# Inverse norms of q and k written to a bank of their own, and the layer input shifted by DMA and split four tiles at a time

## The diff under test

- The input of a local layer is shifted by DMA into the buffer that the feed-forward part also uses, a group of four tiles at a time (stage in_shift). TensorE transposes the four tiles into one bank, ScalarE and VectorE each split that bank in one instruction, into hT_hi and hT_lo of four tiles with one buffer per lane.
- A shift is five DMAs. The row that crosses from one group to the next goes through a small tile, carry; the shift of the feed-forward part, four DMAs before, is made in the same way and no longer waits for the norm of the group before.
- The inverse norms go to a bank that the schedule picks for ScalarE (inv), and k's bank is free once the rotary products are read.
- The output projection wo writes into the bank oT that its own input was read from, not into a bank y.
- Costs and biases of the scheduler have new values, so the order of stages on all engines is another.

```diff
+    def layer_input(self, s, f, age):
+        add = self.add
+        m = f * GROUP
+        source = [("i_norm", s, f) if layer_of(m) == 0 else ("ff_add", s, f - GROUPS)]
+        add("in_shift", s, f, "SP", 350, source, age)
+        add("xT", s, f, "PE", 440, [("in_shift", s, f)] + [(j, s, m - 1) if m else None for j in "qkv"], age, ["xT"])
+        add("hi", s, f, "ACT", 490, [("xT", s, f)], age)
+        add("lo", s, f, "DVE", 610, [("hi", s, f)], age)
...
-        add("xT", s, m, "PE", 115, [("i_norm", s, g) if layer_of(m) == 0 else ("ff_add", s, g - GROUPS),
-                                       lane("q", lane2), lane("k", lane2), lane("v", lane2)], age, ["xT"])
-        add("hi", s, m, "ACT", 370, [("xT", s, m)], age)
-        add("lo", s, m, "DVE", 480, [("hi", s, m)], age)
-        add("q", s, m, "PE", 705, [("lo", s, m), of("tk", two), of("tq", two), of("sums", two)], age, ["q"])
-        add("k", s, m, "PE", 705, [("lo", s, m), of("tk", two), of("tq", two), of("sums", two), ("q", s, m)], age, ["k"])
-        add("v", s, m, "PE", 705, [("lo", s, m), lane("mix", lane3)], age, ["v"])
+        add("q", s, m, "PE", 705, [("lo", s, g), of("tk", two), of("tq", two), of("sums", two)], age, ["q"])
+        add("k", s, m, "PE", 705, [("lo", s, g), of("tk", two), of("tq", two), of("sums", two), ("q", s, m)], age, ["k"])
+        add("v", s, m, "PE", 705, [("lo", s, g), lane("mix", lane3)], age, ["v"])
...
-        add("inv_out", s, m, "ACT", 110, [("inv", s, m), ("rope_k", s, m)], age)
+        add("inv_out", s, m, "ACT", 110, [("inv", s, m), of("roped", two)], age, ["inv"])
...
-        add("wo", s, m, "PE", 910, [("oT", s, m)], age, ["y"])
+        add("mix", s, m, "PE", 1130, [("pT1", s, m), ("v_shift", s, m), of("wo", two)], age, ["oT"])
+        add("oT", s, m, OT_ENGINE, 490, [("mix", s, m)], age)
+        add("wo", s, m, "PE", 895, [("oT", s, m)], age)
...
-TURN_TABLE = 3
+TURN_TABLE = 3.5
-BIAS = {"add_k": 1.5, "add_q": 2.5, "attend": -3.75, "down": 3.5, "exp0": 1.5, "exp1": 0.5, "ffT": -1.5,
...
+BIAS = {"add_q": 1.25, "attend": -3.75, "down": 3.5, "exp0": 1, "exp1": 0.5, "ffT": -3.5, "ff_add": 0.5,
...
-DRAINED_BY = {"xT": "lo", "q": "rope_q", "k": "roped", "v": "v_out", "tq": "qT", "tk": "kT", "s0": "exp0", "s1": "exp1",
-              "p0": "pT0", "p1": "pT1", "oT": "oT", "y": "attend", "ffT": "nT_lo", "gate0": "gelu0", "gate1": "gelu1",
+DRAINED_BY = {"xT": "lo", "q": "rope_q", "k": "rope_k", "inv": "roped", "v": "v_out", "tq": "qT", "tk": "kT", "s0": "exp0", "s1": "exp1",
+              "p0": "pT0", "p1": "pT1", "oT": "attend", "ffT": "nT_lo", "gate0": "gelu0", "gate1": "gelu1",
...
-        self.hT_hi = own("hT_hi", [P, H_SLOTS * P + 1], mybir.dt.float32r)
-        self.hT_lo = own("hT_lo", [P, H_SLOTS * P + 1], mybir.dt.float32r)
+        self.hT_hi = own("hT_hi", [P, GROUP * P], mybir.dt.float32r)
+        self.hT_lo = own("hT_lo", [P, GROUP * P], mybir.dt.float32r)
...
+            def shift_tokens(q, f, carried, signals):
+
+                g = f % GROUPS
+                a = g * GROUP
+                signal = signals[g]
+                up, src = q.shifted[:, a:a + GROUP, 64:128], q.y[:, a:a + GROUP, 64:128]
+                sp.dma_start(q.shifted[:, a:a + GROUP, 0:64], q.y[:, a:a + GROUP, 0:64]).then_inc(signal, 16)
+                sp.dma_start(up[16:128, :, :], src[15:127, :, :]).then_inc(signal, 16)
+                sp.dma_start(up[1:16, :, :], src[0:15, :, :]).then_inc(signal, 16)
+                sp.dma_start(up[0:1, 1:GROUP, :], src[127:128, 0:GROUP - 1, :]).then_inc(signal, 16)
+                if g == 0:
+                    if f:
+                        sp.wait_ge(signals[1], SHIFTS * 16 * (f // GROUPS))
+                    sp.dma_start(carried, src[127:128, GROUP - 1, :]).then_inc(signal, 16)
+                else:
+                    sp.wait_ge(signals[0], SHIFTS * 16 * (f // GROUPS + 1))
+                    sp.dma_start(up[0:1, 0, :], carried).then_inc(signal, 16)
...
+                if stage == "in_shift":
+                    if m * GROUP // TILES % LAYERS == 0:
+                        sp.wait_ge(input_norm.normed_ready, NO["input", s, m] + 1)
+                    else:
+                        sp.wait_ge(ff_added, NO["ff", s, m - GROUPS] + 1)
+                    shift_tokens(q, m, carry[s:s + 1, :], q.in_shifted)
                 if stage == "ff_shift":
                     sp.wait_ge(attended, NO["local", s, GROUP * m + GROUP - 1] + 1)
-                    if m:
-                        sp.wait_ge(ff_norm.normed_ready, NO["ff", s, m - 1] + 1)
-                    up, src = q.shifted[:, :, 64:128], q.y[:, :, 64:128]
-                    sp.dma_start(q.shifted[:, a:a + GROUP, 0:64], q.y[:, a:a + GROUP, 0:64]).then_inc(q.y_shifted[g], 16)
-                    sp.dma_start(up[16:128, a:a + GROUP, :], src[15:127, a:a + GROUP, :]).then_inc(q.y_shifted[g], 16)
-                    sp.dma_start(up[1:16, a:a + GROUP, :], src[0:15, a:a + GROUP, :]).then_inc(q.y_shifted[g], 16)
-                    last = min(GROUP, TILES - 1 - a)
-                    sp.dma_start(up[0:1, a + 1:a + 1 + last, :], src[127:128, a:a + last, :]).then_inc(q.y_shifted[g], 16)
+                    shift_tokens(q, m, carry[LANES + s:LANES + s + 1, :], q.y_shifted)
...
-                    if lay == 0:
-                        pe.wait_ge(input_norm.normed_ready, NO["input", s, m // GROUP] + 1)
-                    else:
-                        pe.wait_ge(ff_added, NO["ff", s, m // GROUP - GROUPS] + 1)
+                    pe.wait_ge(q.in_shifted[m % GROUPS], SHIFTS * 16 * (m // GROUPS + 1))
                     b = take_bank(pe, "xT", s, m)
-                    filled(pe.transpose(b[:, 0:P], q.y[:, t, :], ident[:, :]), "xT", s, m)
+                    for i in range(GROUP):
+                        mm = pe.transpose(b[:, i * P:(i + 1) * P], q.shifted[:, m % GROUPS * GROUP + i, :], ident[:, :])
+                    filled(mm, "xT", s, m)
...
-                    at = m % H_SLOTS * P
+                    at = m % GROUP * P
...
-                    b = take_bank(pe, "y", s, m)
+                    b = bank("oT", s, m)
                     for c in range(PAIRS):
                         mm = pe.matmul(b[:, 0:D], oT[:, k % RING, c, :], wo[:, lay, c, :], start=(c == 0), stop=(c == PAIRS - 1))
-                    filled(mm, "y", s, m)
+                    mm.then_inc(wo_ready, 1)
...
-                    ins = act.activation(q.hT_hi[0:64, at:at + P], b[0:64, 0:P], ACT.Copy)
-                    if t < TILES - 1 and m % H_SLOTS < H_SLOTS - 1:
-                        ins = act.activation(q.hT_hi[64:128, at + 1:at + P + 1], b[64:128, 0:P], ACT.Copy)
-                    else:
-                        ins = act.activation(q.hT_hi[64:128, at + 1:at + P], b[64:128, 0:P - 1], ACT.Copy)
-                        nxt = (m + 1) % H_SLOTS * P
-                        before = b[64:128, P - 1:P] if t < TILES - 1 else zero_col[64:128, :]
-                        ins = act.activation(q.hT_hi[64:128, nxt:nxt + 1], before, ACT.Copy)
-                    ins.then_inc(hi_ready, 1)
+                    act.activation(q.hT_hi[:, :], b[:, :], ACT.Copy).then_inc(hi_ready, 1)
...
-                    act.wait_ge(products_k, k + 1)
                     act.wait_ge(inv_norm_ready, k + 1)
-                    act.activation(bank("k", s, m)[:, 0:2 * HEADS], inv_norm[:, k % RING, :], ACT.Copy).then_inc(inv_in_bank, 1)
+                    b = take_bank(act, "inv", s, m)
+                    filled(act.activation(b[:, 0:2 * HEADS], inv_norm[:, k % RING, :], ACT.Copy), "inv", s, m)
...
-                    b = bank("xT", s, m)
-                    at = m % H_SLOTS * P
-                    dve.wait_ge(hi_ready, k + 1)
-                    dve.tensor_tensor(q.hT_lo[0:64, at:at + P], b[0:64, 0:P], q.hT_hi[0:64, at:at + P].bitcast(fp32), ALU.subtract)
-                    if t < TILES - 1 and m % H_SLOTS < H_SLOTS - 1:
-                        ins = dve.tensor_tensor(q.hT_lo[64:128, at + 1:at + P + 1], b[64:128, 0:P],
-                                                q.hT_hi[64:128, at + 1:at + P + 1].bitcast(fp32), ALU.subtract)
-                    else:
-                        dve.tensor_tensor(q.hT_lo[64:128, at + 1:at + P], b[64:128, 0:P - 1],
-                                          q.hT_hi[64:128, at + 1:at + P].bitcast(fp32), ALU.subtract)
-                        nxt = (m + 1) % H_SLOTS * P
-                        before = b[64:128, P - 1:P] if t < TILES - 1 else zero_col[64:128, :]
-                        ins = dve.tensor_tensor(q.hT_lo[64:128, nxt:nxt + 1], before,
-                                                q.hT_hi[64:128, nxt:nxt + 1].bitcast(fp32), ALU.subtract)
-                    ins.then_inc(lo_ready, 1)
+                    dve.wait_ge(hi_ready, NO["in", s, m] + 1)
+                    dve.tensor_tensor(q.hT_lo[:, :], bank("xT", s, m)[:, :], q.hT_hi[:, :].bitcast(fp32),
```

(91 more changed lines are left out.)

1 line of the change is left out of this document (removed).

## The program it belongs to

```python
x = x + 0.5 * _L0_ffn_ref(_layernorm(x), ...)      # two layers, below
x = x + _L0_attn_ref(_layernorm(x), W_qkv)         # one head of 128, causal
x = x + 0.5 * _L0_ffn_ref(_layernorm(x), ...)

def _layer(x, wqkv, qs, ksc, wo, lg, lb, w1, b1, w2, b2):
    h = shift_token(x)         # columns 64 to 127 come from the token before
    q, k, v = split(h @ wqkv)  # 8 heads of 64
    q = l2norm(q) * qs
    k = l2norm(k) * ksc
    q, k = rotary_xpos(q, k)
    o = local_attention(q, k, v)       # windows of 64, each sees the one before
    x = x + o @ wo
    h = layernorm(shift_token(x)) * lg + lb
    a, g = split(h @ w1 + b1)
    return x + (a * gelu(g)) @ w2 + b2
```

## The kernel as it stood

| | us |
|---|---|
| median of three executions | 1535.06 (1532.64 to 1536.25) |
| the profiled execution, its time | 1533.16 |
| its span | 1531.4 |
| TensorE busy in it | 1369.2 (89%) |
| VectorE busy | 1249.3 (82%) |
| ScalarE busy | 1227.3 (80%) |
| GpSimd busy | 1043.3 (68%) |
| chain that ended last, by engine | TensorE 31%, VectorE 26%, ScalarE 20%, GpSimd 9%, issue 6%, SyncE's queue 4%, DMA 4% |

### One profiled run, no edit

How to read it: one execution, slowest core, us unless ns; L and a number is a source line. 1 busy time by engine, 2 the same in 40 slices (tenths; PEclk the granted TensorE clock), 3 DMA queues, 4 the chain that set the end, 5 groups by cost and what they waited for, 6 DMA issues and landing times.

```text
span 1531.4 us, 41083 instructions
## 1 busy us (share of the span) xinstructions
PE 1369.2 (89%) x15240; PEld 1119.7 (73%) x15240; DVE 1249.3 (82%) x2664; ACT 1227.3 (80%) x3896; POOL 1043.3 (68%) x768
## 2 busy tenths in 40 slices
PE   2798899999999999899989898999989999998985
PEld 2587777777877777777777776877777777777864
DVE  5887888879887988789778788978997888878682
ACT  2789888877887788788877888887778878998873
POOL 2887688846654777687766778765667558868471
PEclk9999999999999999999999999999999999999998
DMA  5111101101010101112111121100111111111111
GB/s 186 29 36 26 43 22 29 33 22 25 23 30 22 35 22 36 49 30 56 37 29 39 26 57 29 36 19 22 29 25 29 22 29 29 40 32 26 36 29 28
DMA packets 68594, 53.78 MB, mean 35 GB/s; under 512 B 39216, under 2 KB 51888, under 8 KB 68400
## 3 DMA queue, kind: packets, MB, share of 16 engines
q1 hardware_dynamic: 67536, 50.05, 13.7%
q10 hardware_dynamic: 864, 1.12, 0.2%
HBM read 9.20 MB, written 2.10 MB: 7 GB/s over the span
## 4 chain that ended last, share of the span: by engine, by line
PE 31%; DVE 26%; ACT 20%; POOL 9%; issue 6%; SPq 4%; DMA 4%; POOLq 0%; DVEq 0%; ACTq 0%
ACT probs L875 7%; PE bank L763 4%; POOL inv_norm L1146 3%; DMA shifted<-y 3%; DVE norm L1024 3%; DVE rope_a L1032 3%; PE bank L687 3%; DVE rope_a L1017 3%; DVE rope_b L1019 3%; PE bank L737 3%; PE bank L728 2%; POOL rope_a L1138 2%; PE bank L706 2%; DVE neg_max L1038 2%; ACT pT L882 2%
## 5 line engine op out<-in xcount | busy, mean ns | idle before, releaser
L875 ACT ACTIVATE probs<-bank,neg_max 128x128 f32<-128x128 f32 x1024 | 365.8, 387 | 40.2 <-DVE neg_max L1038 38.5
L1138 POOL TENSOR_TENSOR rope_a<-rope_a,rope_b 128x512 f32<-128x512 f32 x256 | 326.0, 1280 | 100.9 <-DVE rope_b L1019 100.8
L1146 POOL TENSOR_TENSOR inv_norm<-norm,minus_half 128x16 f32<-128x16 f32 x128 | 375.6, 2935 | 10.7
L1152 POOL TENSOR_TENSOR probs<-probs,inv_sum 128x1024 f32<-128x1024 f32 x128 | 243.8, 1905 | 178.4 <-DVE inv_sum L1044 178.3
L875 ACT ACTIVATION_READ_ACCUMULATOR probs<-bank,neg_max 128x1 f32 x1024 | 231.5, 226 | 0.0
L1017 DVE TENSOR_TENSOR rope_a<-bank,cos_t 128x512 f32<-128x512 f32 x256 | 174.1, 680 | 29.7 <-ACT squares L845 28.6
L679 PE MATMUL bank<-wqkv_lo,hT_hi 128*128 128x512 f32 x384 | 182.4, 475 | 13.2 <-DVE rope_b L1019 4.1
L1038 DVE TENSOR_REDUCE neg_max<-bank 128x4 f32<-128x512 f32 x256 | 169.8, 681 | 15.6 <-PE bank L706 14.2
L687 PE MATMUL bank<-ident,rope_a 128*128 128x128 f32 x1024 | 149.8, 283 | 28.2 <-DVE rope_a L1032 26.3
L1032 DVE TENSOR_TENSOR rope_a<-rope_a,bank 128x1024 f32<-128x1024 f32 x128 | 154.9, 1210 | 24.6 <-POOL rope_a L1138 13.2
L1019 DVE TENSOR_TENSOR rope_b<-bank,sin_t 128x512 f32<-128x512 f32 x256 | 174.2, 680 | 0.0
(11 more groups left out here) (123 smaller groups left out, 2958.9 us busy)
## 6 DMA issues: line engine op xcount, KB each, us to landing
v_even<-v_odd SPq DMA_DIRECT2D x240, 128.0 KB, 2.3
shifted<-y SPq DMA_DIRECT2D x32, 128.0 KB
shifted<-y SPq DMA_DIRECT2D x32, 112.0 KB
y<-in_x SPq DMA_DIRECT2D x8, 256.0 KB, 5.8
x<-in_x SPq DMA_DIRECT2D x8, 256.0 KB, 5.4
out_x<-x SPq DMA_DIRECT2D x8, 256.0 KB, 3.1
probs<-in_wqkv SPq DMA_DIRECT2D x1, 768.0 KB, 6.5
pT<-in_wqkv SPq DMA_DIRECT2D x1, 768.0 KB, 8.1
```

The source lines that it names most:

```text
L875: ins = act.activation(probs[:, shared_slot("local", s, m), i, :], b[:, c * P:(c + 1) * P], ACT.Exp, bias=neg_max[:, k % RING, i:i + 1], s ...
L1138: pool.tensor_tensor(rope_a[:, k % RING, cols], rope_a[:, k % RING, cols], rope_b[:, cols], ALU.add).then_inc((added_q, added_k)[j], 1)
L1146: pool.tensor_tensor(inv_norm[:, k % RING, :], norm2[:, k % RING, :], minus_half[:, :], ALU.pow).then_inc(inv_norm_ready, 1)
L1152: pool.tensor_tensor(probs[:, slot, :, :], probs[:, slot, :, :], inv, ALU.mult).then_inc(probs_ready, 1)
```

## Expected

TensorE was taken to bound the steady part, with about 107 us of holes winnable through faster VectorE and ScalarE answers. From 1535 us, 33 won by the split and 5 given back made 1507 us, range 1480 to 1538.

## Measured

New time over old: 1.022, so slower.

The changed kernel takes 1567.55 us (median of four, 1565.43 to 1572.85), the kernel before on the same chips 1533.85 us: a ratio of 1.022 (95% interval 1.0188 to 1.0251), 34 us slower. The forecast was 28 us faster.

What follows compares the result with a forecast made beforehand.

Steps and rivals of the forecast that it cites:

- 5 us given back: At the shift of the layer input: 3 us for the first shift in the open, 2 us for buffer handovers.
- The new shifts hide behind the other sequence, only the first stands open: At the layer input's DMA token shift: latency hidden by the other sequence's work, except the first shift, estimated at 3 us.
- 33 us are won by the split: At the transposed input's split: ScalarE loses 56 us, VectorE 59 us; by chain shares worth 19 + 14 = 33 us.
- weighting the saved busy time by each engine's share of the chain of work that ended last: For the split's saving: 32% of VectorE's and 25% of ScalarE's busy times lie on the chain, giving 33 us.
- The single four-tile buffer costs 2 us in handovers: At the split input's single buffer: a handover at each of 32 groups, 2 us on the path in all.
- The other side: On SyncE's in-order queue: shifts delay v's shift and the next group, 37.8 us exposed; 1545 us, chance of slower 0.12.

## Afterwards

### Why the prediction was wrong

The prediction was 1507 us, 28 us faster: 33 us won by the cheaper split of the input, 5 us given back. Measured were 34 us slower. The main cause is that shifts by DMA land later than the fixed order of stages allows for, and that the in-order engines stand for them; it has two parts, and the runs put a number on each: 42 us for the new shift of the layer input and 34 to 38 us for the longer shift of the feed-forward part.

- **"The new shifts hide behind the other sequence, only the first stands open": this step failed.** TensorE stood 50.1 us at the transposes of the layer input for DMAs of the new shift, and ScalarE and VectorE stood behind it. With these DMAs left out and the order kept, those waits were 8.7 us and the kernel took 1525.6 instead of 1567.6 us, so this part costs 42 us where 3 us had been set down. The first shift alone already took more than those 3 us: the first transposes began 5.0 us later. With the DMAs issued in the same places, but the transposes not waiting for them, it took 1527.9 us: it is the latency, not the load on the queue. Another sequence gives work to fill with only if the order puts it there. One shift takes 5.0 us from the sum to the transposes, 3.8 us of them SyncE's issue of five DMAs; the plan that made the order counted 2.75 us for all.
- **The feed-forward shift's new form was not priced at all: the other failed step.** It went from four DMAs to five, with the row between groups through a small tile. The kernel before with this part alone took 1568.6 instead of 1530.6 us, 38 us slower, more than the whole measured loss. The first of its 32 shifts is 1.0 us longer (4.35 to 5.35 us from the last sum to the statistics of the feed-forward norm, which read it), and VectorE's idle time before these statistics rose over all shifts from 37.7 to 65.3 us. In the changed kernel itself, with the input's DMAs left out, going back to four DMAs took 33.6 us off. The sign was there before the change: VectorE stood 37.8 us for the existing shift, so it was already exposed, and each us added to it was paid in full or more. The part over the waits goes with TensorE's granted clock. Between two traces with the same order, with five DMAs and with four, it was 0.974 and 0.985, and TensorE was busy 15.5 us longer for the same matmuls.
- **"33 us are won by the split": the busy time came out as forecast, the 33 us are not shown.** The split's busy time fell from 75.7 to 20.6 us on ScalarE and from 80.9 to 21.9 us on VectorE. Without the input's DMAs, and with the feed-forward shift as it was, the kernel took 1492.0 us against 1532.3 us before, 40 us faster. That sum holds the split, the inverse norms' own bank, the shared bank of the output projection and the new order together; they were not taken apart. That weighting the saved busy time by each engine's share of the chain of work that ended last came near to the size of the whole group may be luck. One result speaks against it: with both kernels planned anew in the same way, and their waits on shifts down to 21.1 and 7.7 us, the changed one was not faster at all but 10 us slower.
- **"The single four-tile buffer costs 2 us in handovers": no cost is seen.** Without the input's DMAs TensorE waited 4.3 us at the projections for the split to be ready, against 3.7 us in the kernel before, and ScalarE did not wait for the buffer at all.
- **The other side was named and priced too low.** It took the input's shift as exposed like the existing one, 37.8 us, which is near the 42 us measured, and came to 1545 us. That the size came near is in part luck; it left out that the existing shift would itself grow. The mechanism told was SyncE's queue holding up v's shift and the next group; with the DMAs on the queue but not in front of the transposes, that costs some 2 us, which is hardly clear of the noise. The exposure was that of TensorE at its own transposes.

The steps from the kernel before to the changed one are then 40 us less for the rest of the change, 34 us more for the feed-forward shift and 42 us more for the input's shift, from 1532 to 1568 us. They add up because the parts were taken out one after the other, so the sum is no check by itself. The independent check is the feed-forward shift put into the kernel before, 38 us against 34.

The loss does not come from the DMAs as such, but from an order that did not allow for their real latency. With the issue costs of the trace in the plan and new biases the full changed kernel took 1507.0 us, and TensorE's and VectorE's waits on shifts fell from 117.3 to 21.1 us. It is by chance the number of the forecast, and it is no gain of the change, as the kernel before took 1497.4 us with a plan made in the same way.

### What to carry to other kernels

When an order is fixed ahead of time, compare the latency that it assumes for a DMA with the trace: issue of all its parts on the queue, plus landing. Here 2.75 us stood in the plan for 5.0 us, and a new plan with the measured issue times in it was worth 33 us to the kernel before and 60 us to the changed one. What new biases would give with the old costs was not tried. If a consumer already idles for a DMA each time it comes, price every addition to that DMA at its full length times its count, and look at the small parts too: with a fifth DMA for one row of 256 bytes in each shift, about 1 us longer, the kernel before took 38 us more.

### What the hardware showed that was not expected

The time to issue a DMA on SyncE's queue did not follow the bytes that it moves. In the kernel after:

```profile
L618 SPq DMA_DIRECT2D shifted<-y x64: 653/654/764, 31.1 to 1537.0; - x64
L619 SPq DMA_DIRECT2D shifted<-y x64: 652/663/1230, 31.9 to 1537.7; - x64
L620 SPq DMA_DIRECT2D shifted<-y x64: 937/956/1438, 32.7 to 1538.4; - x64
L621 SPq DMA_DIRECT2D shifted<-y x64: 737/754/769, 33.7 to 1539.4; - x64
L628 SPq DMA_DIRECT2D shifted<-carry x32: 578/585/639, 42.9 to 1540.2; - x32
```

The columns are the shortest, median and longest issue in ns. 128 KB (L618) take 654 ns and one row of 256 bytes (L628) 585 ns, and the dearest is 15 partitions (L620), 956 ns for 15 KB. So the shift's DMAs, one after the other on one queue, were mainly a chain of their issues, 3.6 us for the five. The Trainium skill, page "DMA: Bandwidth & Descriptors", section "Issuing engines are not separate DMA queues", says that issuing from several engines saves only the sequencer's time, "which is usually small relative to the DMA itself". Here that time was the larger part of the shift, 3.8 of 5.0 us, so the measurement differs from the sentence; an issue from a second engine was not tried.
